# Dispatch weights turned by DMA transposes, semaphores in place of GpSimd's drains, and four x tiles loaded at the outset

## The diff under test

GpSimd's `e.drain()` between two small operations that depend on each other is replaced by a semaphore that the first increments and GpSimd itself waits for, in `normalize`, `second_rstd`, `row_norm` and `row_scale`; the one drain of the second block that followed the loads moves ahead of them. Tiles 2 and 3 of x get buffers of their own for a while (`x2_b[0]` and `x2_b[1]`, needed later for something else), so that four tiles are loaded at the outset and tiles 4 and 5 wait for tiles 0 and 1. In the second block the 16 TensorE transposes of a slot tile and VectorE's two copies out of PSUM go; SyncE's queue issues one DMA transpose a tile from `a_sm` to `a_tm` instead, behind the logits' store and the next slot embeddings. ScalarE's exp waits for that transfer before it overwrites `a_sm`, and dispatch for both its semaphores. Eight in place of four of the first hidden chunks stand between dispatch 55 and 56.

```diff
+            def x_home(i):
+                return x2_b[i - 2] if i in (2, 3) else x_ln[i % 2]
+
+            def x_wait(e, i):
+                if i in (2, 3):
+                    e.wait_ge(xl2_in[i - 2], 16)
+                else:
+                    e.wait_ge(xl_in[i % 2], 16 * (i // 2 + (i < 2)))
+
...
                     def load_ln(i):
-                        if i >= 2:
+                        if i in (4, 5):
+                            e.wait_ge(ln_ok, i - 3)
+                        elif i >= 6:
                             e.wait_ge(ln_ok, i - 1)
-                        e.dma_start(x_ln[i % 2][:], dr["x"][i * 128:(i + 1) * 128, :]
-                                    ).then_inc(xl_in[i % 2], 16)
+                        e.dma_start(x_home(i)[:], dr["x"][i * 128:(i + 1) * 128, :]
+                                    ).then_inc(xl2_in[i - 2] if i in (2, 3) else xl_in[i % 2], 16)
 
                     e.dma_start(c_fm[:], dr["c_fm"][:]).then_inc(c_in, 16)
                     load_ln(0)
...
                     for dst, src in ((ident_bf, "ident_bf"), (gx_col, "gx_col"),
                                      (gs_col, "gs_col"), (ones_bf, "ones_bf"), (mask, "mask")):
                         e.dma_start(dst[:], dr[src][:]).then_inc(const_in, 16)
+                    load_ln(2)
+                    load_ln(3)
                     e.dma_start(b_out_row[0:1, :], dr["b_out"][:]).then_inc(bout_in, 16)
-                    for i in range(2, 9):
+                    for i in range(4, 9):
                         load_ln(i)
                     for s in range(SLOTS):
                         t = op_tile(s + 1)
                         if t is not None:
+                            if t < 2:
+                                e.wait_ge(ln_ok, t + 3)
                             if t == 2:
                                 e.wait_ge(gab_ok, 1)
                             if t >= 3:
...
 
                     def normalize(i):
                         e.wait_ge(bn_ok, i + 1)
-                        e.wait_ge(xl_in[i % 2], 16 * (i // 2 + 1))
+                        x_wait(e, i)
                         r = rst1[:, i:i + 1]
                         e.tensor_scalar(r, mv1[:, 2 * i + 1:2 * i + 2], 1.0, 1e-5,
-                                        ALU.mult, ALU.add)
-                        e.drain()
-                        e.tensor_tensor(r, r, mhalf[:, 0:1], ALU.pow)
-                        e.drain()
+                                        ALU.mult, ALU.add).then_inc(var1_ok, 1)
+                        e.wait_ge(var1_ok, i + 1)
+                        e.tensor_tensor(r, r, mhalf[:, 0:1], ALU.pow).then_inc(rst1_ok, 1)
+                        e.wait_ge(rst1_ok, i + 1)
                         e.tensor_scalar(nb1[:, i:i + 1], mv1[:, 2 * i:2 * i + 1], r, -1.0,
-                                        ALU.mult, ALU.mult)
-                        e.drain()
+                                        ALU.mult, ALU.mult).then_inc(nb1_ok, 1)
+                        e.wait_ge(nb1_ok, i + 1)
                         if i >= 2:
                             e.wait_ge(lt_mm, i - 1)
-                        e.tensor_scalar(ln_bf[i % 2][:], x_ln[i % 2][:], rst1[:, i:i + 1],
+                        e.tensor_scalar(ln_bf[i % 2][:], x_home(i)[:], rst1[:, i:i + 1],
                                         nb1[:, i:i + 1], ALU.mult, ALU.add
                                         ).then_inc(ln_ok, 1)
 
...
                         e.wait_ge(mean_ok, i + 1)
                         e.wait_ge(x2_sq, i + 1)
                         e.tensor_scalar(rst2[:, i:i + 1], ssq2[:, i:i + 1], 1.0 / D, msq2[:, i:i + 1],
-                                        ALU.mult, ALU.subtract)
-                        e.drain()
+                                        ALU.mult, ALU.subtract).then_inc(var2_ok, 1)
+                        e.wait_ge(var2_ok, i + 1)
                         e.tensor_tensor(rst2[:, i:i + 1], rst2[:, i:i + 1], mhalf[:, 0:1], ALU.pow
                                         ).then_inc(rst2_ok, 1)
 
                     def row_norm(i):
                         e.wait_ge(h2_sq, i + 1)
                         e.tensor_scalar(ssn[:, i:i + 1], ssn[:, i:i + 1], 1e-24, 1.0 / D,
-                                        ALU.max, ALU.mult)
-                        e.drain()
+                                        ALU.max, ALU.mult).then_inc(ms2_ok, 1)
+                        e.wait_ge(ms2_ok, i + 1)
...
                 def _(e):
                     def stats(i):
                         o = 12 * (i % 2)
-                        e.wait_ge(xl_in[i % 2], 16 * (i // 2 + 1))
+                        x_wait(e, i)
                         for half in range(2):
                             e.bn_stats(st1[:, o + 6 * half:o + 6 * half + 6],
-                                       x_ln[i % 2][:, half * 512:(half + 1) * 512])
+                                       x_home(i)[:, half * 512:(half + 1) * 512])
                         e.drain()
                         e.bn_aggr(mv1[:, 2 * i:2 * i + 2], st1[:, o:o + 12]).then_inc(bn_ok, 1)
 
...
                     e.dma_start(se_tok[i % 2], dr["slot_embeds"][i * 128:(i + 1) * 128, :]
                                 ).then_inc(st_in[i % 2], 16)
 
+
+                def to_tokens(i):
+                    q, s4 = i // 4, i % 4
+                    e.wait_ge(nrm_ok, i + 1)
+                    if s4 == 0 and q >= 2:
+                        e.wait_ge(d_mm, 8 * (q - 1))
+                    e.dma_start_transpose(
+                        a_tm[q % 2].rearrange("p (n s) -> p n s", s=512)
+                        [:, :, s4 * 128:(s4 + 1) * 128], a_sm[i % 2]).then_inc(tt_in[i % 2], 16)
+
                 for i in range(3):
                     load_tok(i)
...
                     e.dma_start(dr["L_sp"][i], l_sb[i % 2]).then_inc(l_out[i % 2], 16)
                     if i + 3 < SC:
                         load_tok(i + 3)
+                    if i >= 1:
+                        to_tokens(i - 1)
                     if i >= 9 and (i - 9) % 4 == 0:
                         gq = (i - 9) // 4
                         e.wait_ge(d_ev, 8 * gq + 8)
                         e.dma_start(dr["sl_sp"][gq], sl[gq % 2]).then_inc(sl_out[gq % 2], 16)
+                to_tokens(SC - 1)
                 e.wait_ge(l_mm, 4 * SC)
                 e.wait_ge(w1_cv, 16 * 4)
                 for k in range(2):
...
                 def row_scale(i):
                     e.wait_ge(ss_ok, i + 1)
                     e.tensor_scalar(rscale[:, i:i + 1], ssq_se[:, i:i + 1], 1e-24, 1.0 / D,
-                                    ALU.max, ALU.mult)
-                    e.drain()
+                                    ALU.max, ALU.mult).then_inc(ms_se, 1)
+                    e.wait_ge(ms_se, i + 1)
                     e.tensor_tensor(rscale[:, i:i + 1], rscale[:, i:i + 1], nhalf[:, 0:1], ALU.pow
                                     ).then_inc(rs_ok, 1)
 
                 e.memset(nhalf[:], -0.5)
+                e.drain()
                 load_se(0)
                 load_se(1)
...
-                e.drain()
                 for i in range(SC):
                     row_scale(i)
                     if i % 4 == 1 and 1 <= i // 4 < 7:
...
                                           start=(j == 0), stop=(j == DJ - 1))
                         mm.then_inc(l_mm, 1)
 
-                def to_tokens(i):
-                    e.wait_ge(nrm_ok, i + 1)
-                    for pk in range(2):
-                        if i >= 1:
-                            e.wait_ge(t_ev, 2 * (i - 1) + pk + 1)
-                        for t8 in range(8):
-                            nt = pk * 8 + t8
-                            tr = e.transpose(p_t[pk][:, t8 * 128:(t8 + 1) * 128],
-                                             a_sm[i % 2][:, nt * 128:(nt + 1) * 128], ident_bf[:])
-                        tr.then_inc(t_mm, 1)
-
                 def dispatch(n):
                     q, dt = n // 8, n % 8
                     if dt == 0:
-                        e.wait_ge(t_ev, 2 * (4 * q + 4))
+                        for i in range(2):
+                            e.wait_ge(tt_in[i], 16 * (2 * q + 2))
                     if n >= 2:
                         e.wait_ge(d_ev, n - 1)
                     for nt in range(NT):
...
                         e.wait_ge(rb_ev, 4)
                     if t >= 2:
                         e.wait_ge(p_ev, 2 * (t - 1))
-                    elif t == 0:
-                        e.wait_ge(t_ev, 2 * SC)
-                    else:
+                    elif t == 1:
                         e.wait_ge(d_ev, 64)
                     for hc in range(HC):
                         if st == 0:
...
 
                 for i in range(SC):
                     logits(i)
-                    if i >= 1:
-                        to_tokens(i - 1)
                     if i >= 5:
                         dispatch(2 * (i - 5))
```

(32 more changed lines are left out.)

## What the kernel has to compute

```python
# x: (8, 2048, 1024); one row of the batch per core
h = layernorm(x) * (1 + ca) + sa                     # sa, ca, ga, sb, cb, gb: six rows of silu(c) @ wmod
x = x + ga * windowed_linear_attention(h)            # 8 heads of 128, features elu(.)+1, window of 7, w_out, b_out
h = layernorm(x) * (1 + cb) + sb
xn = rms_norm(h, gamma_x); se = rms_norm(slot_embeds, gamma_slot)
logits   = einsum('bsd,etd->bset', xn, se)           # 2048 tokens x (8 experts x 512 slots)
dispatch = softmax(logits, axis=1)                   # over the tokens
slots    = einsum('bsd,bset->betd', xn, dispatch)
processed = gelu(slots @ w1) @ w2                    # hidden 4096
combine  = softmax(logits.reshape(b, s, e*t), -1)    # over the slots
out = x + gb * einsum('bnd,bsn->bsd', processed, combine)
```

## Baseline

| | us |
|---|---|
| median of 3 runs (lowest, highest) | 2095.4 (2093.62, 2099.05) |
| the profiled execution: its own time / span of its slowest core | 2088.4 / 2086.9 |
| spans of the eight cores | 2072.2 to 2086.9 |
| TensorE busy | 1876.3 (90%) |
| VectorE / ScalarE / GpSimd busy | 736.1 / 583.5 / 185.8 |

### Its profile

One profiled execution on the slowest core, in us unless ns is written; L12 is line 12 of the kernel. 1 busy time (PEld: TensorE's weight loads), 2 busy tenths in 40 slices (PEclk: granted clock), 3 DMA queues, 4 the chain that ended last, 5 costly groups with the idle time before them and its releaser, 6 DMA issues.

```text
span 2086.9 us, 25126 instructions; the slowest of 8 cores (2072.2 to 2086.9 us)
## 1 busy us (share of the span) xinstructions
PE 1876.3 (90%) x9504; PEld 875.9 (42%) x9504; DVE 736.1 (35%) x966; ACT 583.5 (28%) x856; POOL 185.8 (9%) x336
## 2 busy tenths in 40 slices
PE   1467888745999999999999999999999999999998
PEld 0233433312444444444444444444444444444443
DVE  1246655523755565551010000000000001149994
ACT  0142455533434343431112030303020211312220
POOL 3333211210111010000000000000000000000000
PEclk9988999867999999999999999999999999999999
DMA  8778312246668986343010100000000002448751
GB/s 141 126 132 161 92 46 77 87 111 168 192 172 196 193 207 164 129 180 143 6 36 1 41 1 23 18 16 26 16 26 11 31 11 71 162 129 259 240 200 61
DMA packets 74102, 213.86 MB, mean 102 GB/s; under 512 B 6145, under 2 KB 35201, under 8 KB 64386
## 3 DMA queue, kind: packets, MB, share of 16 engines
q1 hardware_dynamic: 53458, 145.12, 20.6%
q0 software_dynamic: 20528, 67.13, 16.7%
HBM read 194.42 MB, written 76.55 MB: 130 GB/s over the span
## 4 chain that ended last, share of the span: by engine, by line
PE 73%; issue 2%; DVE 1%; DMA 1%; ACT 0%; DVEq 0%; POOL 0%; SPq 0%; POOLq 0%; ACTq 0%
PE bank L1094 21%; PE bank L1115 21%; PE bank L1075 10%; PE bank L1052 10%; PE bank L1152 9%; PE bank L1064 1%; DMA xn_tm<-L_sp 1%; DVE m_run L1267 1%; ACT reg_h L1353 0%; PE bank L1133 0%; SPq L977 0%; PE bank L1162 0%; DVE reg_a L1231 0%; DVE xn_tm L1260 0%; DVE m_run L1216 0%
## 5 line engine op out<-in xcount | busy, mean ns | idle before, releaser
L1384 ACT ACTIVATE reg_h<-bank 128x512 bf16<-128x512 f32 x256 | 152.7, 597 | 706.5 <-PE bank L1094 706.5
L1252 DVE TENSOR_TENSOR reg_e<-bank,gb_rep 128x512 bf16<-128x512 f32 x56 | 36.1, 686 | 690.3 <-PE bank L1115 690.3
L1052 PE MATMUL bank<-hx,reg_h 128*128 128x512 bf16 x1024 | 230.1, 384 | 40.1 <-ACT reg_h L1353 24.6
L1115 PE MATMUL bank<-xn_tm,reg_h 128*128 128x512 bf16 x1024 | 226.2, 379 | 0.0
L1115 PE MATMUL bank<-reg_a,reg_h 128*128 128x512 bf16 x1024 | 226.2, 379 | 0.0
L1075 PE MATMUL bank<-reg_a,xn_tm 128*128 128x512 bf16 x1024 | 225.7, 379 | 0.5 <-DVE reg_s L1241 0.5
L1094 PE MATMUL bank<-reg_s,reg_f 128*128 128x512 bf16 x1024 | 222.6, 379 | 0.2 <-DVE reg_s L1241 0.2
L1094 PE MATMUL bank<-reg_s,hx 128*128 128x512 bf16 x1024 | 222.5, 379 | 0.0
L1052 PEld LDWEIGHTS bank<-hx,reg_h 128*128 128x128 bf16 x1024 | 100.9, 99 | 163.1 <-issue 46.0
L1094 PEld LDWEIGHTS bank<-reg_s,hx 128*128 128x128 bf16 x1024 | 100.3, 98 | 121.0 <-issue 0.6
L1115 PEld LDWEIGHTS bank<-reg_a,reg_h 128*128 128x128 bf16 x1024 | 100.3, 98 | 120.7
(11 more groups left out here) (148 smaller groups left out, 1719.9 us busy)
## 6 DMA issues: line engine op xcount, KB each, us to landing
L_sp<-reg_h SPq DMA_DIRECT2D x32, 1024.0 KB, 5.6
xn_tm<-L_sp SPq DMA_DIRECT2D x20, 1024.0 KB, 12.7
rm_rep<-slot_embeds SPq DMA_DIRECT2D x32, 512.0 KB, 6.2
w_bf<-w POOLq DMA_DIRECT2D x12, 1024.0 KB, 11.2
x_ln<-x SPq DMA_DIRECT2D x16, 512.0 KB, 4.7
xn_tm<-wmod POOLq DMA_DIRECT2D x32, 256.0 KB, 10.3
x_b<-x SPq DMA_DIRECT2D x16, 512.0 KB, 3.4
x_sp<-x_b SPq DMA_DIRECT2D x16, 512.0 KB, 2.9
```

Of the source, the lines that this page charges most:

```text
L1052: mm = e.matmul(bank[nb][:, 0:512], se_g[(i // 4) % 2][:, c:c + 128], hx[:, j * HS + nb * 512:j * HS + (nb + 1) * 512], start=(j == 0), st ...
L1115: mm = e.matmul(bank[4 + 2 * (t % 2) + half][:, 0:512], reg_h[:, hc * 512 + st * 128:hc * 512 + (st + 1) * 128], w2_at(hc, half), start=(h ...
L1384: e.activation(reg_h[:, hc * 512:(hc + 1) * 512], bank[u % 4][:, 0:512], AF.Gelu).then_inc(h_act, 1)
```

## Expected

Bounds: GpSimd's drains and late x tiles early, the same drains at the second block's head, TensorE's transposes in the slot loop. Gains of 50 of 70.9 us and 30 of 33.8 us sum to 80 us: 2015 us, between 1980 and 2100.

## Timing with the edit

The kernel now needs 1.2% more time.

The changed kernel took 2121.5 us beside 2095.4 us of the kernel before; the ratio is 1.0124, with a 95% interval of 1.0092 to 1.0156. It is slower by 1.2%. Forecast were 2015 us. In some executions, of either kernel, the cores of one die run at a lower granted clock and the time is several per cent longer; these times, and all that follow, are medians without such executions (with them, 2123.4 and 2097.2 us).

The account below looks back on a forecast made before the run.

Parts of the forecast that it names:

- The semaphores and x tiles free about 50 of 70.9 us.: First 200 us and head of second block: waits of 36.2 + 10.1 + 24.6 us mostly freed; 50 us counted on.
- the 24.6 us at the head of the second block: TensorE's wait for ScalarE, itself waiting 37.9 us for the first row scale behind GpSimd's drains; counted among the 70.9 us.
- A transfer of 512 KB costs 2.7 us of the DMA engines.: Slot loop: one slot tile's DMA transpose, estimated at the loop's 197 GB/s at a DMA share of 0.95.
- The DMA keeps up and "the weight casts can slip", so the transposes give 30 of 33.8 us.: Slot loop: tiles are issued well ahead of use, so removing TensorE's transposes from the path gives 30 of 33.8 us.
- 85 us of transfers: Slot loop: DMA time estimated for 32 slot tiles at about 2.7 us each.
- The gain of the transposes themselves.: Slot loop: TensorE is busy without a gap, its 33.8 us of transposes lie on the path; 30 us expected back.
- The strongest way to the other side: Slot loop: transfers at a quarter rate, 10.6 us each, 340 us in all; loop grows 170 us, about 2215 us; slower 0.19.

## Review

### Why the prediction was wrong

**The main cause.** The DMA transposes arrive late while GpSimd's casts of w1 and w2 run. The DMA transposes are the transfers on SyncE's queue that turn a tile of dispatch weights, and the casts are the transfers issued by GpSimd that make bfloat16 copies of w1 and w2 in HBM. With the turning put back on TensorE the kernel took 2051.8 us, 1.9% under before; with the transposes kept and only the casts moved out of the slot loop, into the attention block, it took 2036.9 us, 2.5% under before. With both in the loop it is 1.2% over. Moving the casts without the transposes was worth nothing (2050.9 us). So neither the transposes nor the casts are the loss; it is the two together.

**How it reaches the end.** In the changed kernel a transfer landed in 22.2 us on the median between 560 and 800 us, and in 7.0 us between 840 and 960 us (the last cast landed at 867 us); with the casts moved away it was 7.6 us over the loop. There are two buffers of weights, so ScalarE's exp of tile i waits for the transfer of tile i-2 (113.3 us in ten waits on the slowest core), the next tile's softmax comes late, and with it its transfer. TensorE waited 48.7 us for transfers at the start of a group of four tiles (10.7 of them ahead of the first dispatch) and 29.3 us for VectorE's evictions, which stand behind the late softmax in VectorE's order. With such holes the granted clock was lower: 0.78 to 0.88 on the mean of four stretches of 50 us between 600 and 850 us, in which TensorE was busy for 21 to 43 us; that is part of the time at 1.2 GHz. It was 1.00, 2.4 GHz throughout, in the same loop before, where TensorE was busy without a gap. The dispatch matmuls took 238.5 us in place of 225.7.

**Point by point.**

- *The semaphores and x tiles free about 50 of 70.9 us.* Roughly right in size: with TensorE turning the weights as before, they gave 1.9%, 38 us. The first logits came 26.5 us earlier (428.9 for 455.4 us, mean of the cores) and the stretch from there to the first dispatch was 9.4 us shorter (66.7 for 76.1 us). The waits behind the drain fell from 109.1 to 0.5 us, but GpSimd's wait for VectorE's statistics grew from 49.5 to 107.9 us. What I counted on too much is the 24.6 us at the head of the second block: 15.9 us of it stay in the changed kernel: ScalarE, in its order, stands before the copy of the third tile's logits until the slot embeddings of the fourth have landed, 26.06 us after their issue, while the first loads of w1 are on their way (40.8 us to landing). A wait of 15.5 us for VectorE at the same place, which I left out, became 20.5 us. The semaphores and the x tiles were not tried apart.
- *A transfer of 512 KB costs 2.7 us of the DMA engines.* The size was not far off with the casts out of the way: 3.3 us, 157 GB/s.
- *The DMA keeps up and "the weight casts can slip", so the transposes give 30 of 33.8 us.* This is the step that failed. I set 85 us of transfers against the share that is free late in the loop, 0.33 taken, and not against the stretch in which the casts run, where up to 0.95 was taken; and I priced a transfer beside casts like one alone. In the worst stretch, from 750 to 800 us on the slowest core, the packets of SyncE's queue took 9.8 us of the engines for each MB, where it was 3.5 us from 900 to 950 us without casts; the share read 1.19, and at times as little as 18 GB/s was moved. The casts of w2 came later too, in 15.0 us on the median, where they took 10.1 us, with a maximum of 31.6 in place of 13.8 us. They have no deadline in the loop and the transposes have one, but nothing in the order of the instructions makes the casts the ones that slip. My sum by shares would not have been enough either: 0.95 and 3.3 us in each tile of 13.8 us, 0.24, make 1.19, but the share that was measured is made up otherwise, by fewer transfers that each take longer. With only the four casts of w1 in the loop, one at every fourth tile, at a share of 0.90, nothing was lost (418.2 us from first to last dispatch, beside 418.4 with none).
- *The gain of the transposes themselves.* It is 14 us and not 30 even with the casts away: 2036.9 beside 2050.9 us. A tile of the loop takes 13.81 us in place of 14.71, so 16 transposes by TensorE held the path for 0.90 us, 29 us for 32 tiles; the 33.8 us are busy time, of which a part overlaps the matmuls behind. The loop up to the first expert_out is 21 us shorter (460.0 for 481.0 us), but from the first logits to the first dispatch it is 5.9 us longer (71.8 for 65.9 us): there TensorE has nothing else to do while the first group's last transfer is on its way, 12.29 us from issue to landing, and stands 8.0 us for it.
- *The strongest way to the other side*, a transfer of 10.6 us and a loop longer by 170 us, named the right place and the wrong reason: the transfer isn't slow by itself, and the loop up to the first expert_out grew by 38.8 us on the mean of the cores.

Two sentences of the Trainium skill bear on it. In DMA: Bandwidth & Descriptors, section Queues, rings and completion order, it says that a DMA engine takes turns between the queues that have work for it, packet by packet; the landing times of 7.0 and 22.2 us agree with a transfer that shares its turns, but no run here shows the turns themselves. The same page of the Trainium skill, section Latency and other measured facts, gives 261 GB/s for a DMA transpose whose middle dimension is not contiguous, measured on one kernel; this case's runs give 157 GB/s with the casts away, by the difference of two kernels' queue shares, and the measurement decides here.

What stays open: why the packets of the transposes take so much longer beside casts. That the engines had too much to move is not the whole of it, since they moved 18 to 64 GB/s in the first 14 us of the stretch from 750 to 800 us, at a busy share of 0.9 or more. Whether it is the pace of the casts, the turns between small packets of the one queue and large ones of the other, or where w2 lies in HBM, wasn't tried; w2's eight casts in the loop without w1's, and the same casts spread evenly over it, would tell.

### What to carry to other kernels

When work moves from an engine to the DMA queues, look at the very stretch in which it has to land, and not at the mean of the loop or its quietest part: with one cast at every fourth tile and a share of 0.90 nothing was lost here, with casts at every tile or two and a share of 1.18 all of the gain and more. The sum of shares is a first check only; put the GB/s beside the share, since the share above 1 came here with fewer GB/s. A transfer with a deadline that shares the engines with one that has none was not served first here; move the latter to a stretch in which the share is low (the attention block at 0.2), and measure both moves apart and together, since each alone showed no gain or a loss. A drain on an engine that also issues loads is worth replacing by a semaphore: here it was 38 us together with two more x tiles loaded early.

### What the runs showed of the hardware

- GpSimd's operation behind a drain started up to 19.9 us late when loads had been issued just before it (109.1 us in eight waits); with a semaphore of its own in place of the drain the same operations waited 0.5 us in all, with the same loads issued by GpSimd.
- A DMA transpose of a 128 x 2048 bfloat16 tile adds 2,080 packets, nearly all of 256 bytes by the count (66,560 more packets under 512 bytes for 32 tiles), holds SyncE, which issues it, for 5.5 us on the median with the casts away (2.0 to 25.2 us), and lands at the earliest after 5.8 us.
- In the worst stretch beside casting transfers between two places in HBM, issued by GpSimd, the packets of the queue that carries the transposes took 9.8 us of the 16 DMA engines for each MB, and 3.5 us in a stretch without casts; the casts' own packets took 6.8 us for each MB, and 7.3 us in the kernel without DMA transposes. For 14 us the engines were busy at 0.9 or more and moved 18 to 64 GB/s.
- The cores drift apart where transposes and casts share the loop and the DMA share reads above 1: first to last dispatch took 432.4 or 432.5 us on all eight cores before, 417.9 to 418.8 us with the casts moved, and 459.9 to 496.6 us in the changed kernel.
